# Level products of two units in two row halves, read-outs and masked copies by pairs, and new instruction orders in an RWKV layer

## The chip, the cores and the metric

One core of a Trainium2 chip runs the whole kernel, in one launch. The metric is device time in microseconds (us) of that core; the profile is one execution taken by the hardware profiler. All data is float32. In the program an engine runs its own instruction list in order and waits for others by semaphores: PE is TensorE (matmul; the weight loads are listed as PEld), DVE is VectorE, ACT is ScalarE, POOL is GpSimd, and SP issues the DMA copies.

## The reference, cut to what matters

Input is 32 sequences of 128 tokens with 512 channels. Each goes through a layer norm, five token-shift mixes, the projections r, k, v, g and a decay w, a linear-attention recurrence with 32 heads of 16 channels, a group norm, an output projection, and a feed-forward part. The recurrence is what the change touches:

```python
def step(s, rkvw):
    r_t, k_t, v_t, w_t = rkvw
    a = k_t[:, :, :, None] * v_t[:, :, None, :]
    out = jnp.einsum('bhk,bhkd->bhd', r_t, u * a + s)
    return (a + w_t[:, :, :, None] * s, out)
xs = tuple((jnp.moveaxis(t, 1, 0) for t in (r, k, v, w)))
_, outs = jax.lax.scan(step, s0, xs)
```

`u` is a vector per head and channel (faaaa): the "bonus" of a token on itself.

## The kernel before, in words

**Blocks and steps.** Two sequences make a block; there are 16 blocks. The program is written out as steps -2 to 17, without a loop on the chip. In step i each piece of work runs for block i plus an offset that the table AHEAD (line 91) names: projections one block ahead, group norm and feed-forward one or two blocks behind. For each engine a list (PE_ORDER, ACT_ORDER, DVE_ORDER, POOL_ORDER, SP_ORDER, lines 101 to 112) gives the order of the pieces in a step; the first and the last steps have lists of their own (lines 120 to 147). Nothing is scheduled on the chip: an engine that waits holds all that follows in its list.

**The recurrence without a scan.** The 128 tokens are cut into two chunks of 64. Pairs of tokens inside a chunk are handled by *levels*: lags 1, 2 and 3 within groups of 4 tokens by elementwise products summed over a head (names hs_0, hs_1: one `headall` matmul for each 32x32 tile, line 1338), and longer lags by matrix products whose operands carry the products of decays (the chain on DVE, names chain0, chain0b, chain0c and chain1 to chain1c, lines 638 to 734; its counterpart for r on POOL, rch0 to rch1b, lines 497 to 535). A *unit* is one sequence of the block and one group of 128 channels, so 8 heads; a block has 8 units, numbered 0 to 7, four for each sequence.

**Level products, A0 to A7** (`levels`, line 1130). For a unit there are 24 short products (line 1148; the result has 4 to 28 rows, 8 heads times 4 columns) and 8 long ones (line 1155; 16 or 32 rows, 8 heads times 16 columns, 128 input rows). Their right-hand operand `rm` is block diagonal by head: SP copies r into it head by head, 8 copies for a unit (`mask`, M0 to M7, line 397). There are two `rm` buffers, one for even and one for odd units. The products go to the PSUM bank `at_ps`; ACT evicts it to `at` (`evict`, E0 to E7, line 973).

**Read-outs, V0 to V7** (`read_out`, line 1193). Eight products bring in the state before each chunk (lines 1205 and 1209, 128 input rows), and sixteen multiply the evicted `at` with v (line 1218, two row halves into two banks of `att_ps`).

**The second use of a bank.** `kv_ps` holds in turn: k of the first chunk turned to tokens (kt0, kt1, line 1160), the state that the first chunk leaves (kv0, kv1, line 1171; masked and added on DVE at lines 826 and 830), and the finished attention turned back to tokens (aT0, aT1, line 1183; evicted by ACT as att0, att1).

**The other banks.** `pairs` is four banks, used as two pairs in turn by the projections and mixes; `hs_0` and `hs_1` write all four. A piece on PE waits until the last reader of its pair is done (`readers_before`, line 353). Readers that matter here: DVE reads wv (line 881), wo (line 849) and g (line 812); ACT reads v (line 969) and rr (line 964).

**The bonus.** DVE writes r·u·k into the first 128 of 320 columns of `lag` (line 652), hs sums it with the lag 1 and lag 2 products in one matmul of 320 columns, and the result times v goes to `bonv` (line 799).

**Other names.** mixWV, mixKR and mixG are the mixes; z and decay the decay network; xT, yT, x2T, vt_0 and vt_1 are transposes; h is the first mixing product; wo is the output projection; kk, rr and wv are the feed-forward products; gn_sum to gn_scale the group norm; attb0 and attb1 the sum of read-outs and bonus on DVE; vtm0 and vtm1 ACT's copy of turned v; dec0 and dec1 ACT's decay of a state; F0, F1, S0, S1 the state loads into `kvs` and `s0`. A suffix .0 or .1 is one half of a piece; @0 and @1 are pieces of the last block by sequence.

Of the kernel before, what the change touches and what calls it, by code (L numbers as in the profile page):

```python
# [44 lines left out]
JOINT = {"mixWV": ("mixW", "mixV"), "mixKR": ("mixK", "mixR"), "mixKW": ("mixK", "mixW"), "mixR": ("mixR",),  # L45
# [12 lines left out]
 "v": 1,  # L58
# [39 lines left out]
    "kt0": 0, "kt1": 0, "kv0": 0, "kv1": 0, "F0": 1, "F1": 0, "dec0": 0, "dec1": 0, "attb1": -1, "attb0": 0, "aT1": -1, "aT0": 0}  # L98


PE_ORDER = ["kt0", "V7", "hs_0", "kv0", "A0", "mixWV", "aT1", "V0", "wv.0", "wv.1", "A1", "vt_1", "V1", "hs_1", "A2", "V2",
 "v.0", "v.1", "A3", "mixKR", "kt1", "V3", "z", "kv1", "k.0", "yT", "k.1", "decay", "A4", "mixG", "aT0", "r.0",
 "xT", "r.1", "A5", "V4", "wo.0", "wo.1", "g.0", "A6", "V5", "x2T", "g.1", "h", "A7", "V6", "vt_0", "kk.0",
 "kk.1", "rr.0", "rr.1"]
ACT_ORDER = ["kt0", "dec0", "E0", "att1", "E1", "vtm1", "E2", "gn_square", "gn_std", "v", "E3", "kt1", "z", "yT", "dec1",
 "k", "decay", "xT", "E4", "r", "E5", "E6", "x2T", "g", "h", "att0", "E7", "vtm0", "kk", "rr"]
DVE_ORDER = ["attb1", "hs_0", "kv0", "mixV", "mixW", "gn_sum", "chain1", "wv", "chain1b", "hs_1", "gn_var", "chain1c",
 "mixK", "gn_rec", "attb0", "ln1_stats", "mixR", "kv1", "ln1", "mixG", "xT", "wo", "ln2_stats", "ln2", "chain0",
 "x2T", "g", "xr", "chain0b", "chain0c"]
POOL_ORDER = ["hs_0", "bon0", "mixV", "gn_sub", "hs_1", "rch1", "rch1b", "mixW", "wv", "mixK", "gn_scale", "ln1_stats", "yT",  # L110
 "mixR", "mixG", "bon1", "ln2_stats", "rch0", "rch0b"]
# [8 lines left out]
PE_EDGE = {-1: ["mixKW", "mixR", "k.0", "k.1", "z", "decay", "r.0", "mixV", "r.1", "mixG", "v.0", "v.1", "g.0", "xT", "g.1",  # L120
      "h", "vt_0"],
    LAST: ["kt0", "V7", "kv0", "hs_0", "aT1", "A0", "wv.0", "vt_1", "wv.1", "A1", "V0", "V1", "hs_1", "A2", "A3", "kt1",
      "V2", "kv1", "yT", "V3", "A4", "aT0", "wo.0", "A5", "V4", "yT@0", "wo.1", "A6", "V5", "wo@0", "x2T", "V6",
      "x2T@0", "A7", "V7+", "kk.0", "aT1+", "kk.1", "kk@0", "rr.0", "yT@1", "rr.1", "rr@0"],
    LAST + 1: ["wo@1", "wv.0", "x2T@1", "wv.1", "kk@1", "wv@0", "rr@1", "wv@1"]}
ACT_EDGE = {-1: ["k", "z", "decay", "r", "v", "xT", "g", "h", "vtm0"],
    LAST: ["kt0", "dec0", "E0", "att1", "vtm1", "gn_square", "E1", "gn_std", "E2", "kt1", "dec1", "E3", "yT", "E4",
      "att0", "gn_square@0", "gn_std@0", "E5", "yT@0", "E6", "x2T", "E7", "x2T@0", "att1+", "gn_square@1", "kk",
      "gn_std@1", "kk@0", "yT@1", "rr@0", "rr"],
    LAST + 1: ["x2T@1", "kk@1", "rr@1"]}  # L130
# [1365 lines left out]
```

## Time and profile before

| | |
|---|---|
| median of 3 runs | 1507.39 us (1506.85 to 1512.62) |
| the profiled execution | 1505.76 us, span of its instructions 1504.0 us |
| TensorE clock granted in it | 0.994 |
| PE busy | 1438.4 us (96% of the span), 22954 matmul records |
| DVE, ACT, POOL busy | 909.6, 517.6, 599.2 us (60%, 34%, 40%) |
| DMA | 68.11 MB, 45 GB/s on average |

Busy time is the union of an engine's instructions; for PE their ends are modelled, so a row's length includes a tail of the last product that the next work overlaps. A float32 matmul appears as two records. From one step to the next the work repeats, so a step can be followed in one stretch of some 90 us; the rows shown further on are from the stretch that begins at 765.07 us, unless they say otherwise.

### The profile page before, as it was taken

To read this page: it belongs to the slowest core of one execution; us is meant where nothing else is said; L and a number is where in the kernel's file an instruction comes from. 1 tells how busy PE (TensorE), PEld (TensorE's weight loads), DVE (VectorE), ACT (ScalarE), POOL (GpSimd) and SP (SyncE) were. 2 spreads that over 40 slices of the span, in tenths; PEclk is the share of its full clock that TensorE was granted. 3 is DMA by queue.
4 is the path that set the end of the run, shared out by engine and by line. 5 is a ranking of instruction groups with operands and counts; after the bars stand their busy time and mean duration, and the time that the engine had idled before them with its cause. 6 is when DMAs were issued, how large, how long until landed. Compare 5 with 4: busy or idle time off the path is not lost.

```text
span 1504.0 us, 51989 instructions
## 1 busy us (share of the span) xinstructions
PE 1438.4 (96%) x22954; PEld 1071.4 (71%) x22954; DVE 909.6 (60%) x1990; ACT 517.6 (34%) x911; POOL 599.2 (40%) x528
## 2 busy tenths in 40 slices
PE   8998999999999999999999999999999999999898
PEld 7776876767777676876767777676876767777464
DVE  3667557664675657657574775656657564665542
ACT  1323433323333333432433333333423433332332
POOL 3353516235362433616235362433616235262421
PEclk9999999999999999999999999999999999999899
DMA  8011101011110111101011010111102011010110
GB/s 311 7 49 44 41 26 57 17 41 54 32 59 7 41 54 38 55 22 61 18 41 54 29 56 13 41 55 38 55 10 73 17 41 54 14 55 15 57 31 28
DMA packets 56448, 68.11 MB, mean 45 GB/s; under 512 B 23264, under 2 KB 40032, under 8 KB 55200
## 3 DMA queue, kind: packets, MB, share of 16 engines
q1 hardware_dynamic: 56224, 64.79, 13.9%
q8 instruction: 181, 2.97, 0.8%
q14 instruction: 43, 0.35, 0.1%
HBM read 43.75 MB, written 8.39 MB: 35 GB/s over the span
## 4 chain that ended last, share of the span: by engine, by line
PE 81%; DVE 9%; SPq 4%; issue 2%; DMA 2%; ACT 1%; POOL 1%; DVEq 0%; ACTq 0%; POOLq 0%
PE pairs L1227 31%; PE pairs L1246 20%; PE at_ps L1155 4%; PE pairs L1238 4%; SPq L404 3%; PE at_ps L1148 3%; DVE x L781 3%; PE pairs L1254 3%; PE pairs L1270 2%; PE att_ps L1218 2%; PE pairs L1293 2%; PE pairs L1338 1%; PE pairs L1311 1%; PE pairs L1305 1%; DVE sx L881 1%
## 5 line engine op out<-in xcount | busy, mean ns | idle before, releaser
L1227 PE MATMUL pairs<-x,wts 128*128 128x256 f32 x1760 | 397.0, 380 | 1.1 <-DVE lag L805 0.4
L1227 PEld LDWEIGHTS pairs<-x,wts 128*128 128x128 f32 x1760 | 328.4, 190 | 51.2 <-issue 7.1
L978 ACT ACTIVATE at<-at_ps 128x512 f32<-128x512 f32 x128 | 76.4, 597 | 381.5 <-PE at_ps L1155 190.3
L551 POOL TENSOR_TENSOR x<-x,xnT 128x1024 f32<-128x1024 f32 (+1 forms) x79 | 158.5, 2006 | 63.4 <-DVE x L781 63.4
L781 DVE SCALAR_TENSOR_TENSOR x<-pairs,vecs,sx 128x256 f32<-128x256 f32 x316 | 129.0, 474 | 82.2 <-PE pairs L1270 72.1
L561 POOL TENSOR_TENSOR bonv<-bonv,lag 128x256 f32<-128x256 f32 x32 | 27.1, 847 | 226.8 <-DVE lag L801 226.8
L1227 PE MATMUL pairs<-yT,wts 128*128 128x256 f32 x512 | 113.8, 380 | 3.1 <-POOL yT L551 1.9
L1155 PE MATMUL at_ps<-rm,kc 128*16 128x128 f32 (+1 forms) x2048 | 111.8, 276 | 3.9 <-issue 3.9
L1246 PE MATMUL pairs<-wts,cen 128*128 128x512 f32 x240 | 107.2, 598 | 4.5 <-DVE x L781 4.5
L1246 PE MATMUL pairs<-wts,yT 128*128 128x512 f32 x240 | 107.1, 599 | 0.5 <-POOL yT L588 0.5
L1227 PEld LDWEIGHTS pairs<-yT,wts 128*128 128x128 f32 x512 | 95.9, 190 | 16.1 <-issue 2.0
L1246 PE MATMUL pairs<-wts,sx 128*128 128x512 f32 x240 | 105.6, 592 | 0.0
L1148 PEld LDWEIGHTS at_ps<-rm,kc 128*8 128x8 f32 (+5 forms) x6144 | 67.6, 96 | 49.3 <-issue 34.7
L821 DVE TENSOR_TENSOR bonv<-att_ps,bonv 128x512 f32<-128x512 f32 x32 | 21.2, 663 | 129.5 <-PE att_ps L1218 129.5
L493 POOL TENSOR_TENSOR rstd<-mv,consts 128x2 f32<-128x2 f32 x31 | 6.1, 196 | 230.5 <-DVE mv L742 230.5
L1148 PE MATMUL at_ps<-rm,kc 128*8 128x32 f32 (+5 forms) x6144 | 84.2, 196 | 10.0 <-DMA rm<-rst 7.5
L849 DVE TENSOR_TENSOR x<-pairs,x 128x1024 f32<-128x1024 f32 x15 | 18.4, 1225 | 114.5 <-PE pairs L1246 114.5
L1246 PEld LDWEIGHTS pairs<-wts,cen 128*128 128x128 f32 x240 | 44.3, 190 | 56.5 <-issue 49.9
L1155 PEld LDWEIGHTS at_ps<-rm,kc 128*16 128x16 f32 (+1 forms) x2048 | 77.2, 103 | 6.4 <-issue 6.0
L1246 PEld LDWEIGHTS pairs<-wts,sx 128*128 128x128 f32 x240 | 45.4, 190 | 50.5 <-issue 49.7
L1246 PEld LDWEIGHTS pairs<-wts,yT 128*128 128x128 f32 x240 | 44.3, 190 | 51.7 <-issue 50.4
L1218 PE MATMUL att_ps<-at,vtm 64*32 64x64 f32 x4096 | 59.5, 224 | 8.9 <-ACT at L978 8.4
(198 smaller groups left out, 2621.0 us busy)
## 6 DMA issues: line engine op xcount, KB each, us to landing
rm<-rst SPq DMA_DIRECT2D x1024, 12.0 KB, 1.8
xu<-in_x SPq DMA_DIRECT2D x16, 512.0 KB
wts<-in_wts SPq DMA_DIRECT2D x8, 1024.0 KB, 14.0
kvs<-in_s SPq DMA_DIRECT2D x32, 256.0 KB, 2.9
s<-in_s SPq DMA_DIRECT2D x32, 256.0 KB, 3.8
x<-in_x SPq DMA_DIRECT2D x15, 512.0 KB, 4.9
out<-sx SPq DMA_DIRECT2D x15, 512.0 KB, 3.0
prev<-in_prev SPq DMA_DIRECT2D x32, 4.0 KB, 3.6
```

The costliest lines, as they stand in the source:

```text
L404: sp.dma_start(rm[p][S * h:S * (h + 1), h, :], rst[S * h:S * (h + 1), b, g, R16C:R64A])\
L551: gp.tensor_tensor(t, t, old, ALU.add).then_inc(x5_ready, 1)
L781: last = ve.scalar_tensor_tensor(seqs(mixed(name, a), g), ps[:, :, g * L:(g + 1) * L], vecs[:, vec, g:g + 1], seqs(sx, g), ALU.add, ALU.mult)
L978: ac.activation(at[:, :, :], at_ps[:, :].rearrange("p (h t) -> p h t", h=HG), ACT.Copy)\
L1148: pe.matmul(out[32 * quad:32 * quad + m, :, col:col + 4], kc4[b][:, g, hi - m:hi], rm[p][:, :, cr:cr + 4], start=True, stop=True)
L1155: last = pe.matmul(out[64 * c + lo:64 * c + lo + m, :, 16 * s:16 * s + 16], kc16[b][:, g, first:first + m], rm[p][:, :, cr:cr + 16], start ...
L1218: last = pe.matmul(o[to:to + 32, c, quad, :], vtm[b][rows_, first:first + 32], at[rows_, h, :], start=False, stop=(g == G - 1), skip_group ...
L1227: last = pe.matmul(ps[:, g // 2, TB * (g % 2):TB * (g % 2 + 1)], wts[:, m, k, g * P:(g + 1) * P], source[:, k, :], start=(k == 0), stop=(k ...
L1238: last = pe.matmul(ps[:, 0, TB * g:TB * (g + 1)], wts[:, WK, k, g * P:(g + 1) * P], source[:, k, :], start=(k == 0 and g == 0), stop=(k == ...
L1246: last = pe.matmul(ps[:, b, :], source[:, k, b * L:(b + 1) * L], wts[:, m, k, :], start=(k == 0), stop=(k == G - 1))
L1254: last = pe.transpose(ps[:, g // 2, n:n + L], source(g, b), ident[:, :])
L1270: last = pe.matmul(bank(name, i)[:, b, g * L:(g + 1) * L], maa2[b][lo:lo + MAA, g * P:(g + 1) * P], h1[lo:lo + MAA, b * L:(b + 1) * L], st ...
```

## The change

1. `levels` takes two units of a sequence (L0 to L3 in place of A0 to A7). The second unit's products go to `kv_ps`. The short products are unchanged, one unit after the other. Each long product is cut by input rows: heads 0 to 3 need rows 0 to 63, heads 4 to 7 need rows 64 to 127. First run the upper half of one unit and the lower half of the other, then the opposite halves; in between PE waits until the first set is complete.
2. The state products of the pair are taken out of the read-out and put between the two sets (`states`); for L0 they are a piece of their own, T0. The read-outs V0 to V2 hold the rest for two units; V3p is the last pair's, in the next step.
3. `kv_ps` has to be zero before its level products: DVE clears it after kv0 and kv1, and once more in a new piece zero1 after att1.
4. Masked copies take two units in one copy: 8 for a pair (M0, M2, M4, M6), 24 KB each, into one pair of buffers in place of two alternating ones, so a pair's copies wait until the pair before has been used.
5. The bonus goes to `bonv` in place of `lag`; hs has two matmuls for each tile (128 and 192 columns) in place of one (320).
6. `at` has two buffers. rr runs a step later (in the list it heads the next step). All orders are new.

```diff
-    "wv": -2, "hs_0": 0, "hs_1": 0, "vt_1": 0, "yT": -1, "wo": -1, "x2T": -1, "kk": -1, "rr": -1,
+    "wv": -2, "hs_0": 0, "hs_1": 0, "vt_1": 0, "yT": -1, "wo": -1, "x2T": -1, "kk": -1, "rr": -2,
...
+PE_ORDER = ["rr.0", "kt0", "rr.1", "kv0", "V3p", "hs_0", "L0", "mixWV", "aT1", "T0", "V0", "wv.0", "wv.1", "hs_1", "L1",
+ "v.0", "vt_1", "v.1", "V1", "mixKR", "kt1", "z", "kv1", "k.0", "yT", "k.1", "L2", "decay", "V2", "mixG", "r.0",
+ "xT", "r.1", "wo.0", "L3", "wo.1", "aT0", "g.0", "x2T", "g.1", "h", "vt_0", "kk.0", "kk.1"]
+ACT_ORDER = ["kt0", "dec0", "rr", "E0", "E1", "att1", "E2", "vtm1", "E3", "gn_square", "gn_std", "v", "kt1", "z", "dec1",
+ "yT", "k", "E4", "E5", "decay", "xT", "r", "E6", "E7", "x2T", "g", "h", "att0", "vtm0", "kk"]
+DVE_ORDER = ["kv0", "hs_0", "attb1", "mixV", "mixW", "zero1", "chain1", "wv", "gn_sum", "hs_1", "chain1b", "gn_var",
+ "chain1c", "gn_rec", "mixK", "ln1_stats", "attb0", "mixR", "kv1", "ln1", "mixG", "xT", "wo", "ln2_stats",
+ "ln2", "chain0", "x2T", "g", "xr", "chain0b", "chain0c"]
+POOL_ORDER = ["hs_0", "bon0", "mixV", "rch1", "gn_sub", "mixW", "rch1b", "mixK", "ln1_stats", "gn_scale", "hs_1", "bon1",
+ "mixR", "wv", "yT", "mixG", "ln2_stats", "rch0", "rch0b"]
+SP_ORDER = ["F1", "x", "S0", "M2", "S1", "M4", "F0", "M6", "out", "x2", "M0"]
...
-                b, g, p = n // G, n % G, n % 2
-                if blk.past(UNITS, n - 1):
-                    sp.wait_ge(levels_done, blk.count(UNITS, n - 1))
+                b, g = n // G, n % G
+                if blk.past(UNITS, n):
+                    sp.wait_ge(levels_done, blk.count(UNITS, n))
...
-                    sp.dma_start(rm[p][S * h:S * (h + 1), h, :], rst[S * h:S * (h + 1), b, g, R16C:R64A])\
-                      .then_inc(rm_in[p], 16)
+                    sp.dma_start(rmp[S * h:S * (h + 1), :, h, :], rst[S * h:S * (h + 1), b, g:g + 2, R16C:R64A])\
+                      .then_inc(rm_in, 16)
...
                     ve.tensor_tensor(kvs[b][:, :], kv_ps[:, :], kvs[b][:, :], ALU.add).then_inc(kvs_ready, 1)
+                    ve.wait_ge(kvs_ready, a.count(2, b + 1))
+                    ve.memset(kv_ps[:, :], 0.0).then_inc(zeroed, 1)
+                elif name == "zero1":
+                    ve.wait_ge(at_ready, a.count(UNITS, 2))
+                    if a.past(2, 0):
+                        ve.wait_ge(att_ready, a.count(2, 0))
+                    ve.memset(kv_ps[:, :], 0.0).then_inc(zeroed, 1)
...
+            def long_products(b, parts):
+
                 for s, lo, m in ((1, 0, 16), (3, 32, 16), (2, 0, 32), (3, 0, 32)):
                     for c in range(2):
                         first = REC16 * c + END16[s] - 16 * s + lo
-                        cr = r16 + 48 * c + 16 * (s - 1)
-                        last = pe.matmul(out[64 * c + lo:64 * c + lo + m, :, 16 * s:16 * s + 16],
-                                         kc16[b][:, g, first:first + m], rm[p][:, :, cr:cr + 16],
-                                         start=True, stop=True)
-                last.then_inc(levels_done, 1)
+                        cr = 48 * c + 16 * (s - 1)
+                        for g, p, out, rows_, heads in parts:
+                            last = pe.matmul(out[64 * c + lo:64 * c + lo + m, heads, 16 * s:16 * s + 16],
+                                             kc16[b][rows_, g, first:first + m], rm[p][rows_, heads, cr:cr + 16],
+                                             start=True, stop=True)
+                return last
+
+            def levels(at_, q):
+
+                b, g = q // 2, 2 * (q % 2)
+                if g == 0:
+                    pe.wait_ge(kchain, at_.count(2 * NK, NK * (b + 1)))
+                pe.wait_ge(rm_in, at_.count(16 * HG * UNITS // 2, 16 * HG * (q + 1)))
+                if at_.past(UNITS, 2 * q):
+                    pe.wait_ge(at_ready, at_.count(UNITS, 2 * q))
+                pe.wait_ge(zeroed, at_.count(3, min(q, 2) + 1))
+                x, y = [ps[:, :].rearrange("p (h t) -> p h t", h=HG) for ps in (at_ps, kv_ps)]
+                upper, lower = (slice(0, 64), slice(0, 4)), (slice(64, P), slice(4, 8))
+                short_products(b, g, 0, x)
+                short_products(b, g + 1, 1, y)
+                long_products(b, ((g, 0, x) + upper, (g + 1, 1, y) + lower)).then_inc(upper_done, 1)
+                if q:
+                    states(at_, 2 * q)
+                    states(at_, 2 * q + 1)
+                pe.wait_ge(upper_done, at_.count(G, q + 1))
+                long_products(b, ((g, 0, x) + lower, (g + 1, 1, y) + upper)).then_inc(levels_done, 2)
...
             def turn_att(at_, b):
 
                 pe.wait_ge(attT_ready, at_.count(2, b + 1))
-                pe.wait_ge(kvs_ready, min(at_.count(2, b + 2), 2 * NBLK))
...
+                pe.wait_ge(at_ready, min(at_.count(UNITS, UNITS + 2 * b), UNITS * NBLK))
...
-                            last = pe.matmul(pairs[to:to + 32, quad, 0:LAGW], headall[rows_, rows_], lag[rows_, g, :],
+                            pe.matmul(pairs[to:to + 32, quad, 0:L], headall[rows_, rows_], bonv[b][rows_, g, :],
+                                      start=True, stop=True)
+                            last = pe.matmul(pairs[to:to + 32, quad, L:L + LAGW], headall[rows_, rows_], lag[rows_, g, :],
                                              start=True, stop=True)
```

## Rows read from the trace of the kernel before

**Rows 1.** Windows, ten steps: length; busy PE, PEld, DVE, ACT, POOL; clock, DMA share.

```profile
403.56:1307.83 904.27, 882.04 (x14242) 655.16 (x14240) 566.53 (x1230) 321.47 (x560) 372.17 (x320) 1.00 0.13 40
```

**Rows 2.** Timeline of PE: A3, mixKR, kt1, V3, z (start, length, work [idle before]).

```profile
793.09 0.57 PE L1148 MATMUL at_ps<-rm,kc 128*4 128x32 f32 x46
793.50 0.83 PE L1155 MATMUL at_ps<-rm,kc 128*16 128x128 f32 x15
794.28 1.17 PE L1270 MATMUL pairs<-h,maa 32*128 32x128 f32 x32
795.38 0.66 PE L1168 MATMUL kv_ps<-ident,k 128*128 128x128 f32 x4
795.97 0.32 PE L1205 MATMUL att_ps<-rst,s 128*32 128x64 f32 x8
...
796.33 0.46 PE L1218 MATMUL att_ps<-at,vtm 64*32 64x64 f32 x32
797.22 1.09 PE L1311 MATMUL pairs<-x,dec 128*64 128x128 f32 x16 [0.43 <-DVE x L781]
```

**Rows 3.** Timeline of PE: g.0, then A6 with V5 directly behind it, then x2T.

```profile
827.13 3.62 PE L1227 MATMUL pairs<-x,wts 128*128 128x256 f32 x16
830.68 0.57 PE L1148 MATMUL at_ps<-rm,kc 128*4 128x32 f32 x46
...
832.46 1.09 PE L1254 MATMUL pairs<-ident,cen 128*128 128x128 f32 x8
```

**Rows 4.** Groups by line and shape, PE: busy us, mean ns of one, idle before.

```profile
L1218 PE MATMUL att_ps<-at,vtm 64*32 64x64 f32 x4096 | 59.5, 224 | 8.9 <-ACT at L978 8.4 <-issue 0.5
```

**Rows 5.** Timeline of PE: end of h, with short products of A7 among it.

```profile
838.72 0.74 PE L1298 MATMUL pairs<-xu,maa 128*32 128x128 f32 x10
839.19 0.23 PE L1148 MATMUL at_ps<-rm,kc 128*4 128x32 f32 x4
839.29 0.39 PE L1298 MATMUL pairs<-xu,maa 128*32 128x128 f32 x4
```

**Rows 6.** Timeline of PE and of ACT: hs_0, and ACT's read of rr before it.

```profile
766.39 0.85 PE L1338 MATMUL pairs<-lag,headall 32*32 32x320 f32 x32
765.27 1.03 ACT L964 ACTIVATE sx<-pairs 128x1024 f32<-128x1024 f32 x1 [4.75 <-PE pairs L1246]
```

**Rows 7.** DVE: its mask of kv_ps in the timeline; the program's only PSUM clear.

```profile
768.93 0.69 DVE L826 TENSOR_TENSOR kv_ps<-kv_ps,headall 128x512 f32<-128x512 f32 x1
L634 DVE MEMSET at_ps<- x1: 485/485/485, 1.0 to 1.0; 128x512 f32 x1
```

**Rows 8.** Page, DMA issues (KB each, us to landing); timeline of SP: one unit's masked copies.

```profile
s<-in_s SPq DMA_DIRECT2D x32, 256.0 KB, 3.8
766.96 5.97 SPq L404 DMA_DIRECT2D rm<-rst  x8
```

**Rows 9.** Timeline of PE and of DVE: first work after wv.1, and DVE's read of wv.

```profile
779.57 0.57 PE L1148 MATMUL at_ps<-rm,kc 128*4 128x32 f32 x46
779.67 1.23 DVE L881 TENSOR_TENSOR sx<-pairs,sx 128x1024 f32<-128x1024 f32 x1 [1.18 <-PE pairs L1246]
```

**Rows 10.** Timeline of DVE: gn_var, last of chain1c; first and last of chain0c.

```profile
785.98 1.22 DVE L840 TENSOR_REDUCE gsum<-yT 128x64 f32<-128x1024 f32 x1 [0.33 <-ACT yT L1057]
...
791.02 0.61 DVE L734 COPY k<-kT 128x64 f32<-128x64 f32 x1
...
845.21 0.79 DVE L711 TENSOR_TENSOR du<-cu 128x8 f32<-128x8 f32 x1
...
847.72 0.62 DVE L734 COPY k<-kT 128x64 f32<-128x64 f32 x1
```

**Rows 11.** Timeline of DVE: ln2, and DVE's read of g.

```profile
831.26 1.00 DVE L746 TENSOR_SCALAR cen<-x,mv,rstd 128x512 f32<-128x512 f32 x2 [1.10 <-POOL rstd L495]
...
839.36 1.21 DVE L812 TENSOR_TENSOR gT<-pairs,x 128x1024 f32<-128x1024 f32 x1
```

**Rows 12.** Timeline of PE in the last step: a level product behind its masked copies.

```profile
1419.08 0.57 PE L1148 MATMUL at_ps<-rm,kc 128*4 128x32 f32 x46 [3.23 <-DMA rm<-rst]
```

More of the change, by code:

```diff
@@ L44 @@
          "mixG": (MG, 2, 1, 4)}
[L45 removed]
+JOINT = {"mixWV": ("mixW", "mixV"), "mixKR": ("mixK", "mixR"), "mixKW": ("mixK", "mixW"), "mixR": ("mixR",), "mixK": ("mixK",),
          "mixV": ("mixV",)}
@@ L57 @@
  "vt_1": 1,
- "v": 1,
+ "v": 0,
  "mixK": 1,
@@ L97 @@
     "x": 2, "out": -2, "x2": -1, "xr": -1, "vtm1": 0, "vtm0": 1, "bon1": 0, "bon0": 0,
[L98 to L111, printed above, removed]
@@ L112 @@
-SP_ORDER = ["x", "S0", "M1", "F1", "M2", "M3", "out", "x2", "S1", "M4", "M5", "F0", "M6", "M7", "M0"]
+    "zero1": 0, "kt0": 0, "kt1": 0, "kv0": 0, "kv1": 0, "F0": 1, "F1": 0, "dec0": 0, "dec1": 0, "attb1": -1, "attb0": 0, "aT1": -1, "aT0": 0}
+PE_ORDER = ["rr.0", "kt0", "rr.1", "kv0", "V3p", "hs_0", "L0", "mixWV", "aT1", "T0", "V0", "wv.0", "wv.1", "hs_1", "L1",
+ "v.0", "vt_1", "v.1", "V1", "mixKR", "kt1", "z", "kv1", "k.0", "yT", "k.1", "L2", "decay", "V2", "mixG", "r.0",
+ "xT", "r.1", "wo.0", "L3", "wo.1", "aT0", "g.0", "x2T", "g.1", "h", "vt_0", "kk.0", "kk.1"]
@@ L119 @@
         "ln2", "x2T", "kk", "rr", "wv")
-PE_EDGE = {-1: ["mixKW", "mixR", "k.0", "k.1", "z", "decay", "r.0", "mixV", "r.1", "mixG", "v.0", "v.1", "g.0", "xT", "g.1",
+PE_EDGE = {-1: ["mixKW", "mixR", "k.0", "z", "k.1", "decay", "r.0", "mixV", "r.1", "mixG", "v.0", "v.1", "g.0", "xT", "g.1",
       "h", "vt_0"],
[L122 to L130, printed above, removed]
-DVE_EDGE = {-1: ["mixK", "mixW", "mixR", "ln1_stats", "ln1", "mixV", "mixG", "chain0", "chain0b", "chain0c", "xT", "g"],
-    0: ["hs_0", "kv0", "chain1", "mixV", "mixW", "hs_1", "chain1b", "chain1c", "mixK", "mixR", "ln1_stats", "attb0",
-      "ln1", "kv1", "mixG", "xT", "chain0", "chain0b", "chain0c", "g"],
-    LAST: ["attb1", "kv0", "hs_0", "gn_sum", "chain1", "wv", "gn_var", "chain1b", "gn_rec", "chain1c", "hs_1", "kv1",
-      "attb0", "gn_sum@0", "gn_var@0", "gn_rec@0", "wo", "ln2_stats", "ln2", "wo@0", "ln2_stats@0", "ln2@0", "x2T",
-      "attb1+", "xr", "x2T@0", "gn_sum@1", "gn_var@1", "gn_rec@1"],
+    LAST: ["V3p", "hs_0", "kt0", "kv0", "rr.0", "rr.1", "L0", "vt_1", "T0", "aT1", "wv.0", "wv.1", "hs_1", "L1", "V0",
+      "kt1", "kv1", "V1", "yT", "L2", "wo.0", "L3", "V2", "aT0", "wo.1", "yT@0", "wo@0", "x2T", "x2T@0", "V3",
+      "kk.0", "aT1+", "kk.1", "kk@0", "yT@1", "rr@0"],
```

102 lines of the change are left out of this document (57 added, 45 removed).

## The prediction

> **What bounds the kernel now.** I read the busy time over ten steps first: they take 904.27 us, 90.43 each, and PE is busy for 882.04 of them, 88.20 a step, at a granted clock of 1.00 (the 2.4 GHz level); DVE has 566.53 and POOL 372.17 [rows 1]. The reader is to see that only 2.2 us of a step are left on PE. Then the timeline of PE: one piece starts as the last ends, and the gaps are short, as the 0.43 us before z, which waits for DVE to read the mixes [rows 2]. So PE's work sets the time, and whatever makes PE wait adds to it. The change touches both: it takes work from PE, and its new order moves away pieces that stood between a piece and the reader it waits for. I sum the two per step, then multiply.
>
> **PE's work.** A level product alone takes 794.28 - 793.09 = 1.19 us (short products 0.41, long ones 0.78), a read-out alone 0.82 (state products 0.36 to the start of the rest) [rows 2]; with the read-out directly behind, both take 1.78 [rows 3]. A step has four units apart and four joined: 4 x 2.01 + 4 x 1.78 = 15.2 us.
>
> Afterwards: the nearest row for a half is the rest of a read-out, also 16 products of 64 columns on 64 rows. It takes 0.46, of which 0.22 is the last one's tail [rows 2, 4], so 0.24 for four records on each of eight tiles. A half puts six records on its busiest tile: 0.36. A unit's eight state products put four records on each of four tiles, so 0.24 too; the 0.12 that the 0.36 above leaves is the pause when the row height changes. L1 to L3: short 0.82, two halves 0.72, states of two units 0.48, four pauses 0.48, together 2.50. L0 has no states between and waits 0.2 for its own last product: 1.98. T0 0.60. V0 to V3p: two rests and a pause, 0.60 each. Sum 1.98 + 7.50 + 0.60 + 2.40 = 12.5: **2.7 us saved**.
>
> hs has the same columns in twice the instructions. Nothing can be gained; if the second matmul of a tile held up the next tile, sixteen first ones would come one after the other. In the trace a tile's queue does not hold up others: four short products start at 839.19, before the last four records of h, which stand ahead of them in the program [rows 5]. So I take 0.15 each on hs's 0.85 [rows 6], 0.3 a step. PE's work: 88.2 - 2.7 + 0.3 = **85.8**.
>
> **New waits on PE, in the order of the list.**
> - hs_0 needs ACT's read of rr, 1.03 long; before, hs_0 began as it ended [rows 6]. Between rr.1 and hs_0 stay kv0 (some 0.4, as 24 short products take 0.41) and V3p, 1.0 in all, and the read starts 0.1 to 0.2 late: **0.3**.
> - L0 needs kv_ps cleared. Behind kv0 DVE masks (0.69), adds (the same shape) and clears (0.49) [rows 7], with signals 2.2; PE has V3p, the wait and hs_0, 1.9: **0.3**. The clears themselves and zero1 are on DVE, which has room on average [rows 1]; hs_0 and attb1, queued behind, are ready before mixWV asks.
> - aT1 and V2 need two evictions, each half a 1024-column pass of 1.03, behind a mix or decay of 1.10: **0.1** each.
> - T0 needs S0's load. SP issues F1, x and prev ahead of it, now only after V3p; an issue takes 0.75 (5.97 for eight), the load lands 3.8 later [rows 8]: 6.0, against 5.4 of PE's work. With x's 512 KB in the same engines it could be 1.5, with quicker issues 0. I take **0.5**. The masked copies are half as many, and a pair's 6 us fit between one L and the next, so buffering one pair costs nothing in mid-program; POOL's pieces hs_1, bon1 and wv move back, but yT, behind them, is still ahead of wo.
> - hs_1 stands directly behind wv.1 and writes the banks that DVE must first read. The read ends at 780.90, 1.33 after wv.1 [rows 9]; A1 filled that before: **1.33**.
> - z. From the start of hs_1, PE has 1.00 + 2.50 + 3.55 + 0.59 + 3.55 + 0.60 + 1.10 + 0.59 = 13.5 to the end of kt1 (half a projection 3.55 [rows 3], a set of four transposes 0.59). The other path: vt_1 ends at 7.6; ACT then does vtm1, E3 and gn_square, 2.1 (by columns, from the 1.03); then DVE gn_var and chain1c. Before, from gn_var to the end of chain1c took 791.63 - 785.98 = 5.65; chain0c, with POOL quieter, 848.34 - 845.21 = 3.13, with gn_var 4.35 [rows 10]. So kt1's input is there at 14.1 to 15.4, and z needs mixK read, 1.84 more by the time from mixKR's end to z [rows 2]: a wait of 2.5 to 3.8. If that chain were early, kt1 alone would cover 0.59 of the 1.84, and mixKR would wait 0.5 for ACT's read of v behind V1: 1.75. I take **2.7**, near the lower end of the chain, since POOL has done most of its r products by then.
> - x2T needs ln2, which ended 5.13 after wo.1 (832.26 - 827.13) [rows 3, 11]. Ahead of it stand aT0 and g.0, 4.1; A6 and V5 are gone: **1.05**.
> - kk needs DVE's read of g, over 8.1 after x2T began (840.57 - 832.46); h ended 7.2 after that start (839.68, [rows 5]), vt_0 adds 0.59: **0.35**.
> - Of today's 2.2 I keep **0.5** that has no cause here.
>
> Sum 7.2. A step is 85.8 + 7.2 = 93.0, 2.6 longer. Thirteen steps (2 to 14) have all of it: +34. In the last step PE waits 3.2 for masked copies [rows 12], which become half as many: -3. Profiled execution 1505.8 + 31 = 1537; the median of runs stands 1.6 above the profiled one: **1538 us**. With the waits at their low ends (5.2: 1.33, 1.75, 1.05, 0.35, 0.3 and 0.4) it is 1512; with the chain at 3.8, S0 at 1.5 and hs 0.25 dearer each, 1570.
>
> The Trainium skill (TensorEngine Tiling (Array Packing), Performance Considerations, Instruction Overhead) speaks against the halves: a matmul has some 60 cycles of overhead, so a dimension that is already small should not be cut. An estimate by it, 64 records at 25 ns (60 cycles at 2.4 GHz), is 1.6 us for a pair's long products, about what they take now, and the sum would be that of the third rival. The trace disagrees: 32 records of 64 columns took 0.46 in all.
>
> **Rivals.**
> 1. *No change, 1512.* The waits are at their low ends: E3 and gn_square are not late for DVE, S0 is in time. For it: DVE is busy only 63% of the time. Against: the chain behind hs_1 is nearly without slack. 15%.
> 2. *Faster, 1478.* Tiles of different height and columns run into each other at L1 to L3: the pauses go, and states run beside halves, as joined units save 0.23 today. Level products and read-outs would take 9.9 (short 3.3, halves 2.9, states and rests 1.9 each), 5.3 saved. It decides from a saving of 1.9 under the waits: 5.3 against 7.2, 3.3 against 5.2. With 5.2 the step is 88.4, -2.0; 13 steps and the end -29. Against: rests started only a pause behind the states. 20%.
> 3. *The halves don't run side by side, 1583:* each set costs a unit's old 0.79, +0.86 for each L, 3.4 a step more than forecast, +45. Against: rows 4. 8%.
> 4. *The split hs runs in order, 1616:* sixteen first matmuls at 0.24 (four records of 64 columns' worth) make 3.8 where 0.85 stood, +6 a step, +78. Against: rows 5. 6%. The Trainium skill (TensorE: Matmul & The Clock Gate, What overlaps and what doesn't) has matmuls start and end strictly in program order, which would be this case; the trace disagrees, with four starting 0.1 us ahead of earlier ones.
>
> **How the numbers follow.** The forecast has 51%, with 1512 to 1570 as its own range. No difference under 0.5% (7.5 us) can be told from no change. Faster is rival 2: 20%. Same is rival 1: 15%. Slower is the rest: 65%. The range, 1490 to 1580, leaves out the better part of rival 2, rival 4 and some of rival 3.
>
> **What would show it.** PE busy 85 to 87 a step, but idle 6 to 8, ten steps taking 930; L0 to L3 2.0 to 2.6 each with the long products at half their time; gaps of 1.3 before hs_1 (for DVE line 881's work) and 1 before x2T (for ln2), and 2 to 3 in all at mixKR, kt1 and z; hs 1.0. I am wrong if hs_1 and x2T show no gaps, if level products and read-outs take under 10 us a step, or if hs takes over 2.

## The result and the profile after

The median after is 1703.98 us (4 runs, 1702.36 to 1712.33) against 1507.57 of before beside it: ratio 1.131, 95% interval 1.126 to 1.135, slower. I had forecast slower, 1538 us and at most 1580; the change costs over six times the 31 us that I gave it.

The same ten steps as in [rows 1], window of the kernel after (columns as there):

```profile
440.95:1461.97 1021.02, 909.77 (x16161) 679.75 (x16160) 563.58 (x1260) 319.18 (x560) 379.02 (x320) 0.97 0.12 36
```

A step takes 102.1 us, not 90.4. PE is idle for 111.3 us of the ten steps (22.2 before) and is also busy for 27.7 more. DVE, ACT and POOL have the work they had. What PE waited for in this window (engine, line, what ended it: us in sum, times, longest):

```profile
PE at_ps L1160 <- issue: 14.3, 8, 3.3
PE kv_ps L1160 <- issue: 14.2, 8, 3.1
PE pairs L1371 <- issue: 13.6, 10, 1.4
PE pairs L1287 <- DVE cen L749: 12.4, 10, 1.4
PE pairs L1344 <- DVE x L784: 12.2, 10, 1.2
PE kv_ps L1149 <- issue: 9.1, 6, 2.2
PE pairs L1303 <- issue: 8.8, 10, 2.5
PE pairs L1379 <- ACT hg L1004: 7.7, 10, 0.8
PE at_ps L1149 <- issue: 4.7, 6, 1.3
```

Two kinds stand side by side. Some occur ten times in ten steps, always as long: hs_1 (L1371), x2T (L1287), z (L1344), vt_0 (L1379). These are waits for readers, and I had most of them. The row of hs_1 says "issue", but DVE's read of wv (L889 now) ends at 874.55, just before hs_1 begins, as [rows 9] made me expect:

```profile
873.32 1.23 DVE L889 TENSOR_TENSOR sx<-pairs,sx 128x1024 f32<-128x1024 f32 x1 [2.99 <-PE pairs L1279]
...
874.64 0.48 PE L1371 MATMUL pairs<-bonv,headall 32*32 32x128 f32 x14 [1.36 <-issue]
```

The others have no releaser, vary from nothing to 3.3 us, and stand in the middle of the small products. One front stretch on PE's timeline (start, length, work, idle before):

```profile
852.44 0.84 PE L1251 MATMUL att_ps<-at,vtm 64*32 64x64 f32 x64
853.39 0.48 PE L1371 MATMUL pairs<-bonv,headall 32*32 32x128 f32 x14
...
854.99 0.25 PE L1149 MATMUL at_ps<-rmp,kc 128*4 128x32 f32 x9
855.77 0.49 PE L1149 MATMUL at_ps<-rmp,kc 128*8 128x32 f32 x37 [0.53 <-issue]
...
860.61 0.28 PE L1160 MATMUL at_ps<-rmp,kc 64*16 64x64 f32 x1 [3.08 <-issue]
...
861.22 2.09 PE L1303 MATMUL pairs<-h,maa 32*128 32x128 f32 x32
863.24 1.11 PE L1218 MATMUL kv_ps<-ident,bonv 128*128 128x128 f32 x4
...
927.32 0.60 PE L1218 MATMUL kv_ps<-ident,bonv 128*128 128x128 f32 x4
```

hs takes 1.60 (853.39 to 854.99), where [rows 6] had 0.85. L0 stops among its short products, and for 3.08 us among its long ones. Behind that the same four transposes take 1.11 that take 0.60 further on. The windows of this stretch show why (columns as in [rows 1]):

```profile
853.40:860.60 7.20, 3.52 (x201) 2.58 (x201) 3.39 (x6) 0.00 (x0) 2.42 (x3) 0.86 0.49 152
860.60:866.00 5.40, 5.39 (x155) 4.50 (x155) 2.60 (x7) 1.68 (x3) 0.86 (x1) 0.55 0.10 25
866.00:874.60 8.60, 7.28 (x39) 3.01 (x21) 5.47 (x14) 0.00 (x0) 2.89 (x3) 1.00 0.05 11
```

PE was idle for half of the first window; in the second the granted clock is 0.55, nearly all of it at the 1.2 GHz level. In all ten steps before, the clock was 1.00 [rows 1].

### The profile page after: what moved, and what is told of

Read it like the earlier page. It is cut to its first block, busy times and chain, and to the rows that moved or that the text cites. A ratio compares the mean times of both kernels' runs of the same rounds, so it can differ in the third digit from the quotient of the medians.

```text
span 1702.0 us, 57618 instructions
## 1 busy us (share of the span) xinstructions
PE 1493.4 (88%) x26026; PEld 1117.9 (66%) x26026; DVE 909.3 (53%) x2038; ACT 514.4 (30%) x911; POOL 609.1 (36%) x528
## 3 DMA queue, kind: packets, MB, share of 16 engines
q8 instruction: 205, 3.36, 0.8%
## 4 chain that ended last, share of the span: by engine, by line
PE 74%; DVE 11%; issue 8%; ACT 3%; POOL 2%; DMA 1%; SPq 1%; DVEq 0%; ACTq 0%; POOLq 0%
PE pairs L1260 22%; PE pairs L1279 18%; PE pairs L1271 3%; PE at_ps L1160 3%; PE pairs L1287 3%; PE att_ps L1251 2%; PE at_ps L1149 2%; PE pairs L1373 2%; PE kv_ps L1149 2%; DVE x L784 2%; PE pairs L1303 2%; PE pairs L1326 2%; PE att_ps L1233 2%; PE pairs L1371 1%; DVE bst L741 1%
## 5 line engine op out<-in xcount | busy, mean ns | idle before, releaser
L1260 PE MATMUL pairs<-x,wts 128*128 128x256 f32 x1760 | 406.3, 385 | 2.5 <-issue 1.3
L987 ACT ACTIVATE at<-at_ps 128x512 f32<-128x512 f32 x64 | 38.2, 598 | 458.6 <-PE kv_ps L1160 448.3
L1260 PE MATMUL pairs<-yT,wts 128*128 128x256 f32 x512 | 118.0, 389 | 5.8 <-DVE gT L813 3.3
L1279 PE MATMUL pairs<-wts,yT 128*128 128x512 f32 x240 | 112.3, 612 | 1.3 <-issue 1.3
L1160 PE MATMUL kv_ps<-rmp,kc 64*16 64x64 f32 (+1 forms) x2048 | 78.7, 233 | 21.0 <-issue 21.0
L1160 PE MATMUL at_ps<-rmp,kc 64*16 64x64 f32 (+1 forms) x2048 | 78.2, 233 | 21.4 <-issue 20.1
L857 DVE TENSOR_TENSOR x<-pairs,x 128x1024 f32<-128x1024 f32 x15 | 18.4, 1225 | 126.5 <-PE pairs L1279 126.5
L533 POOL TENSOR_TENSOR rst<-rT,du 128x256 f32<-128x256 f32 x64 | 50.0, 799 | 92.1 <-DVE du L722 92.1
L827 DVE TENSOR_TENSOR kv_ps<-kv_ps,headall 128x512 f32<-128x512 f32 x32 | 22.2, 694 | 105.5 <-PE kv_ps L1209 105.4
L1160 PEld LDWEIGHTS at_ps<-rmp,kc 64*16 64x16 f32 (+1 forms) x2048 | 52.0, 105 | 32.4 <-issue 21.3
L504 POOL TENSOR_TENSOR rT<-rT,t 128x256 f32<-128x256 f32 x32 | 23.6, 739 | 134.6 <-DVE lag L671 134.6
```

Source lines behind the costliest of these rows:

```text
L533: gp.tensor_tensor(rst[:, b, :, col:col + 64].rearrange("p g (l q) -> p g l q", l=4), parts[:, :, c, :, :], carryover[:, :, c, 0:4].unsque ...
L987: ac.activation(at[n % 2][:, :, :], ps[:, :].rearrange("p (h t) -> p h t", h=HG), ACT.Copy)\
L1160: last = pe.matmul(out[64 * c + lo:64 * c + lo + m, heads, 16 * s:16 * s + 16], kc16[b][rows_, g, first:first + m], rm[p][rows_, heads, cr ...
L1260: last = pe.matmul(ps[:, g // 2, TB * (g % 2):TB * (g % 2 + 1)], wts[:, m, k, g * P:(g + 1) * P], source[:, k, :], start=(k == 0), stop=(k ...
L1279: last = pe.matmul(ps[:, b, :], source[:, k, b * L:(b + 1) * L], wts[:, m, k, :], start=(k == 0), stop=(k == G - 1))
```

## Theories

The page of after has one more row that I had passed over, among the DMA queues (packets, MB, share of 16 engines):

```profile
q8 instruction: 205, 3.36, 0.8%
```

3.36 MB in 205 packets is 16 KB a packet. The page lists 26026 matmul and 26026 weight-load records for PE, so this looks like PE's own program: 256 instructions of 64 bytes in a packet. The count bears it out: in every kernel of this study the packets are the number of PE's records (matmuls, loads, waits) divided by 256 and rounded down, as 181 for 46530 in before and 205 for 52642 in after. **Supply theory:** PE's program comes in blocks of 256 instructions, and a run of small products uses a block up before the next is there. The place where one block ends and the next begins is called a *limit* below. **Rival:** the idle time belongs to the new pieces (row halves, two banks, new waits), or the time is a matter of work and order, as I had summed it.

To test this beyond single rows I numbered all records of PE in the trace (matmuls, loads, waits) and divided the number at which an idle time of over 0.06 us ends by 256. In after, 43 idle times in the ten steps leave the same rest, 193 to within one; the waits for readers leave all kinds of rests. In the table, "at limits" is the idle time with that rest, "other" the rest of the idle time; "1.2 GHz" is the time for which the granted clock was at that level. All are us in ten steps (from kt0 of the fifth step to kt0 of the fifteenth).

| kernel | ten steps | PE busy | at limits | other | 1.2 GHz |
|---|---|---|---|---|---|
| before | 904.3 | 882.0 | 5.4 | 16.8 | 0 |
| after | 1021.0 | 909.8 | 58.9 | 52.4 | 64.9 |
| whole long products (e2) | 993.6 | 908.2 | 32.5 | 52.9 | 37.5 |
| first new order (e3) | 1041.8 | 924.3 | 36.3 | 81.2 | 68.3 |
| second new order (e7) | 1044.4 | 923.0 | 63.0 | 58.4 | 81.9 |
| hs by kind (e6) | 1023.4 | 904.8 | 62.1 | 56.5 | 78.5 |
| limits moved, a (e8) | 996.1 | 902.4 | 40.7 | 53.0 | 44.4 |
| limits moved, b (e9) | 1077.6 | 951.6 | 73.4 | 52.6 | 143.4 |
| dense probe in before (e1) | 1041.6 | 965.4 | 60.9 | 15.3 | 112.6 |
| spread probe (e5) | 973.7 | 924.5 | 35.9 | 13.2 | 10.2 |
| long products, dense (e11) | 961.7 | 939.8 | 6.1 | 15.8 | 3.4 |
| before, hs split (e4) | 922.7 | 899.3 | 9.3 | 14.1 | 3.4 |
| before, split by kind (e10) | 925.0 | 891.7 | 19.2 | 14.0 | 6.8 |
| before, padded (e12) | 975.9 | 938.7 | 3.6 | 33.6 | 0 |

## Experiments

### A dense run in the kernel before

In `levels` of before, for A4 alone:

```diff
-                for odd in range(2):
+                for again in range(1 + (step_ if n == 4 and 2 <= step_ <= 13 else 0)):
+                    for odd in range(2):
...
```

> The kernel before, with the 24 short products of the fifth unit (A4) written out i more times in step i, for i from 2 to 13 (the same values again, 90 more sets in all). Supply theory (PE runs out of instructions in a dense run of small products; after, the loads that fill PE's queue came no closer than 3.5 to 4.4 us for 256 instructions, and gaps began after some 900 instructions in 7 us, so a reserve of some 450): a set is 96 instructions, so from 6 to 8 sets on a further set costs 1.3 to 1.6 us and not 0.41; some +70 us, idle time of PE inside these runs with no engine as its cause, and a lower clock behind it. Rival (the idle time in after is a matter of the row halves, the two banks or the new waits): 90 x 0.41 = +37 us, no gap over 0.3 us inside the runs.

Measured (one run): 1647.85 us against 1509.82, +138. The longest run (step 13), PE's timeline:

```profile
1382.22 2.04 PE L1149 MATMUL at_ps<-rm,kc 128*4 128x32 f32 x178
1386.49 1.26 PE L1149 MATMUL at_ps<-rm,kc 128*24 128x32 f32 x128 [2.23 <-issue]
1390.52 1.92 PE L1149 MATMUL at_ps<-rm,kc 128*12 128x32 f32 x128 [2.77 <-issue]
1394.27 1.89 PE L1149 MATMUL at_ps<-rm,kc 128*4 128x32 f32 x128 [1.83 <-issue]
1397.74 1.65 PE L1149 MATMUL at_ps<-rm,kc 128*24 128x32 f32 x108 [1.58 <-issue]
```

The reader should see the count: exactly 128 matmuls (with as many loads: 256 instructions) between one stop and the next, and starts 4.03, 3.75 and 3.47 us apart. The queue's row of the same stretch, 1382 to 1400, and the windows of the run and of what follows:

```profile
q8 instruction: 5, 0.08, 2.0%
```

```profile
1382.20:1399.30 17.10, 8.69 (x678) 7.98 (x680) 2.56 (x2) 2.68 (x6) 2.28 (x1) 0.71 0.10 24
1399.30:1405.00 5.70, 5.70 (x47) 4.82 (x37) 1.57 (x4) 0.00 (x0) 0.00 (x0) 0.50 0.04 12
```

Five packets: one for each block that PE entered. The clock falls to 1.2 GHz during the stops and stays there behind the run. Neither halves, nor two banks, nor a wait of the change are in this kernel, so the rival falls. My +70 was too small for two reasons. I gave PE a reserve of 450 instructions, but the next load begins only when PE enters a block: by the trace's records of the queue one began at 1388.13, 1.6 us after PE had gone on at 1386.49, ended at 1389.05, and PE went on again at 1390.52. Over the whole trace one stop of over 0.3 us follows another at the very next limit 17 times, and PE then went on 3.47 to 4.29 us after it last had. So a block whose instructions take less than some 3.5 to 4.3 us loses the difference. And I left out the lower clock: 112.6 us at 1.2 GHz in these ten steps, none in before.

### The same products, spread; and longer products, dense

The same 90 sets in A1 and A3 to A6, at most two more in one place; and in another kernel 90 more sets of A4's eight *long* products, as dense as the first probe's.

```diff
-                for odd in range(2):
+                more = {3: 2, 4: 1, 5: 2, 6: 2, 1: int(step_ >= 8)}.get(n, 0) if 2 <= step_ <= 13 else 0
+                for again in range(1 + more):
+                    for odd in range(2):
...
```

```diff
-                for s, lo, m in ((1, 0, 16), (3, 32, 16), (2, 0, 32), (3, 0, 32)):
+                for again in range(1 + (step_ if n == 4 and 2 <= step_ <= 13 else 0)):
+                    for s, lo, m in ((1, 0, 16), (3, 32, 16), (2, 0, 32), (3, 0, 32)):
...
```

> The kernel before with the same 90 more sets of 24 short products as the dense probe, in the same steps 2 to 13, but spread: two more each in A3, A5 and A6, one more in A4, and in steps 8 to 13 one more in A1. Same instructions in sum, none of them in a run of over some 400. Supply theory: +37 us of work and at most a load's rest here and there, 1545 to 1560, clock 0.98 or more. Rival (the added instructions cost what they cost in the dense probe wherever they stand, 138 / 90 = 1.5 us a set): 1648.

> The kernel before with the eight long products of A4, not the short ones, written out i more times in steps 2 to 13: 90 more sets of 32 instructions of 0.78 us. Supply theory: 256 such instructions take 6.2 us, longer than the 3.5 to 4.3 that a block needs, so no idle time inside the runs and the higher clock: 90 x 0.78 = +70 us, 1580 (half of what 90 sets of short products cost, though PE's work in them is twice as long). Rival (a long run of any small products gets idle time and the lower clock): +70 of work and some 60 to 80 on top, 1640 or more.

Measured (one run each): 1596.28 against 1515.56, +81; and 1564.88 against 1511.88, +53. The windows of their ten steps, in this order:

```profile
425.34:1399.00 973.66, 924.53 (x17889) 692.10 (x17888) 559.94 (x1230) 321.39 (x560) 364.25 (x320) 0.99 0.13 38
```

```profile
405.26:1366.96 961.70, 939.77 (x15601) 711.52 (x15600) 566.92 (x1230) 321.47 (x560) 372.26 (x320) 1.00 0.13 38
```

Spreading saves 57 of 138, not the 90 to 100 that I expected: 35.9 us at limits are left. Two sets beside a unit's own are 288 instructions of short products, more than a block, which would explain it; which blocks stopped was not taken apart. The long products are the clean half of the pair. The longest run, thirteen sets more, is 9.34 us without a stop:

```profile
1310.96 9.34 PE L1156 MATMUL at_ps<-rm,kc 128*16 128x128 f32 x223
```

At limits there are 6.1 us, as in before. The added work is longer than in the first probe: fourteen sets in a row take 9.27 us here (1310.96 to 1320.23), 0.66 each, so 90 some 60 us against 90 x 0.41 = 37. Yet the time grew by 85 us less: what costs is not a dense run but a block that is short in time. My 1580 had 0.78 a set, the length of a set that stands alone.

### After, with the long products whole

```diff
+                every = (slice(0, P), slice(0, HG))
...
-                long_products(b, ((g, 0, x) + upper, (g + 1, 1, y) + lower)).then_inc(upper_done, 1)
+                long_products(b, ((g, 0, x) + every,)).then_inc(upper_done, 1)
...
-                long_products(b, ((g, 0, x) + lower, (g + 1, 1, y) + upper)).then_inc(levels_done, 2)
+                long_products(b, ((g + 1, 1, y) + every,)).then_inc(levels_done, 2)
```

> The kernel after, with the long products not cut by rows: first all eight of unit x on 128 rows, then, behind the states, all eight of unit y. Work theory (what counts is the columns that pass PE, as in my sum): 0.78 in place of 0.36 for each set, +0.84 for each L, +3.4 a step, +45 us, so 1750. Supply theory: 256 instructions a step fewer, one load of 3.5 to 4.4 us, which pays for the longer products: 1690 to 1715, with less idle time on the long products' line.

Measured: 1666.1 us, ratio 1.104 (1.096 to 1.112), 38 us faster than after, more than either theory gave. In the table the ten steps are 27.4 us shorter, idle time at limits is 26.4 less, and the other idle time is the same to 0.5. PE's busy time did not grow (with half of its time at 1.2 GHz taken off, it grew by 1.1 a step, not by 3.4). L3 without a stop, first in this kernel and then in after (the last row is the piece behind it):

```profile
897.75 0.57 PE L1149 MATMUL at_ps<-rmp,kc 128*4 128x32 f32 x46
...
898.55 0.72 PE L1160 MATMUL at_ps<-rmp,kc 128*16 128x128 f32 x13
899.01 0.26 PE L1233 MATMUL att_ps<-rst,s 128*32 128x64 f32 x2
...
900.41 3.70 PE L1279 MATMUL pairs<-wts,yT 128*128 128x512 f32 x8
```

```profile
818.05 0.57 PE L1149 MATMUL at_ps<-rmp,kc 128*4 128x32 f32 x46
...
819.29 0.22 PE L1160 MATMUL kv_ps<-rmp,kc 64*32 64x64 f32 x1
819.44 0.32 PE L1233 MATMUL att_ps<-rst,s 128*32 128x64 f32 x8
...
820.48 3.70 PE L1279 MATMUL pairs<-wts,yT 128*128 128x512 f32 x8
```

Whole: 2.66 us. In halves: 2.43. All clean L2 and L3 of the two traces agree: 2.67 whole (26 pieces), 2.42 in halves (17 pieces). With the full row height the states start at 899.01, while the long products that began at 898.55 run on to 899.27; with halves the states begin 0.15 us after the last half product has started (819.29 to 819.44), where the half products themselves start some 0.01 apart. So the halves save 0.25 at L2 and L3, not the 0.84 that I took, and more at L0, which has no states between its sets: its long products take 1.07 in halves and 1.66 whole at the shortest. L1 never ran without a stop; with 0 to 0.25 for it that is 1.1 to 1.3 a step in all, near what PE's busy time says. But the halves add 256 instructions a step, and these cost some three times as much: 2.6 a step at limits, and 1.3 of lower clock (PE busy for 58.7 us at 1.2 GHz in after, 33.5 here; half of the difference).

### Two other orders on PE

The list of after, and what each order has in its place (names that stay are left out):

```diff
-"rr.0", "kt0", "rr.1", "kv0", "V3p", "hs_0", "L0", "mixWV", "aT1", "T0", "V0", "wv.0", "wv.1", "hs_1", "L1",
+"V3p", "rr.0", "kt0", "rr.1", "kv0", "hs_0", "L0", "mixWV", "aT1", "wv.0", "T0", "V0", "wv.1", "L1", "hs_1",
...
-"kv1", "k.0", "yT", "k.1", "L2", "decay", "V2", "mixG", "r.0",
+"k.0", "kv1", "yT", "k.1", "L2", "decay", "mixG", "r.0", "V2",
...
-"aT0", "g.0",
+"g.0", "aT0",
```

```diff
-"mixWV", "aT1", "T0", "V0", "wv.0", "wv.1", "hs_1", "L1",
+"mixWV", "aT1", "wv.0", "T0", "wv.1", "V0", "hs_1", "L1",
...
-"L2", "decay", "V2", "mixG", "r.0",
+"L2", "decay", "mixG", "r.0", "V2",
```

> The kernel after, with another order on PE alone, of pieces that do not use the pairs of banks: V3p ahead of rr.0, T0 and V0 between wv.0 and wv.1, L1 ahead of hs_1, kv1 behind k.0, V2 behind r.0, aT0 behind g.0. Same instructions. Supply theory: the dense runs are broken by long projections, so half of the 5.3 us a step without a cause goes, and with it part of the time at the lower clock; the 1.33 before hs_1 goes too: 1.33 + 2.6 + 1 a step, some -65 us, 1640. Rival (only the waits for readers can be moved by an order): -1.33 a step, 1685, idle time without a cause unchanged.

> The kernel after with three pieces moved on PE, none ahead of a piece on which DVE's chains wait: T0 between wv.0 and wv.1, V0 into the wait between wv.1 and hs_1, V2 behind r.0. Same instructions. Supply theory: the front run is 190 instructions shorter and the run at L2 128; about 1 us a step less idle time without a cause, and 0.6 less wait before hs_1: 1.6 a step, 1680. Rival (order does not matter to that idle time): only the 0.6, 1695.

Measured: 1735.39, ratio 1.150 (1.146 to 1.155), and 1733.25, ratio 1.143 (1.135 to 1.152): both slower than after, so both totals missed. The first did what the supply theory says of its own term: 58.9 at limits became 36.3. But the moves opened new waits for readers, 28.9 us more:

```profile
PE pairs L1260 <- DVE lag L806: 17.3, 10, 1.8
...
PE pairs L1279 <- DVE x L784: 8.9, 10, 1.2
...
PE pairs L1260 <- ACT w L1011: 5.8, 10, 0.6
```

v.0 stood directly behind hs_1, wv.0 behind the mixes, r.0 behind the decay. Each piece that I moved was somebody's cover. The second order filled hs_1's wait (13.6 became 5.8), opened the last two of these three, and left the limits at 63.0: the front run was 190 instructions shorter, but that did not make its blocks long enough. PE was also busy for 13 to 15 us more in both. The lower clock accounts for some 8 of it in the second order (PE busy for 74.4 us at 1.2 GHz, 58.7 in after; half of the difference) and for 3 in the first; the rest stays open.

### The limits moved, nothing else

Waits that are always met, in kk (two written waits become one instruction), so that a step of after has 3328 instructions (13 blocks) in place of 3269; the two kernels differ in 118 such waits in step 2 alone:

```diff
+SPARE = {i: [8, 8, 8, 8, 8, 8, 8, 8, 8, 8, 8, 6, 6, 6, 6, 6] for i in range(2, LAST)}
+SPARE[2] = [6, 6, 6, 6, 6, 6, 6, 6, 4, 4, 4, 4, 4, 4, 4, 4]
...
+                        for _ in range(spare[4 * g + k] if spare else 0):
+                            pe.wait_ge(setup, 12)
```

> The kernel after with 59 waits that are always met added to kk in steps 2 to 14 (40 in step 2), so that a step has 3328 PE instructions, 13 times 256, in place of 3269: the limits of the blocks of 256 then fall at the same places in every step. Here kt0 stands where it stood by chance in the step of after that took 98.7 us (163 past a limit, counted over the trace's records). Nothing else is changed. Supply theory: steps 3 to 14 take some 98.7 in place of the mean of 102.1, -41 us, 1660 to 1670. Rival (the idle time belongs to the pieces, not to the limits): as after, 1704, or up to 20 more for the waits, and no difference to the next run.

> The same with 158 waits in step 2 in place of 40, 59 in the steps behind it, so that kt0 stands where it stood in the slowest step of after (25 past a limit, 106.0 us). Supply theory: +3.9 in each of 12 steps, 1750, so 85 us above the run before it with the same work, order and number of instructions in these steps. Rival: no difference to the run before it.

Measured: 1672.92, ratio 1.107 (1.100 to 1.114), and 1777.61, ratio 1.177 (1.171 to 1.182): 3 us above the range that I gave the first, 28 above the 1750 of the second. The same pieces in the same order with the same work are 105 us apart, by where the limits fall. What PE waited for in the ten steps of each:

```profile
PE at_ps L1164 <- issue: 18.0, 10, 2.1
PE pairs L1377 <- issue: 13.6, 10, 1.4
PE pairs L1356 <- issue: 12.6, 10, 1.4
```

```profile
PE pairs L1309 <- issue: 26.5, 20, 3.0
PE kv_ps L1164 <- issue: 24.0, 20, 2.1
PE at_ps L1153 <- issue: 20.1, 19, 1.6
PE pairs L1377 <- issue: 13.6, 10, 1.4
```

The stops no longer wander: 10 or 20 times in ten steps at one line (L1377 is hs_1's wait for its reader, the same in both). Between the two, the limits differ by 32.7 us, the other idle time by 0.4, and PE's busy time by 49.2: with the limits at the wrong places 143.4 us pass at 1.2 GHz, and PE is busy for 128.4 of them (41.2 of 44.4 in the first), so half of the difference, 43.6, is work that took twice as long. Here the lower clock costs more than the stops that stand ahead of it.

### hs alone

Part 5 alone in before; in after, and then in before with part 5, the loops of hs changed over (all 128-column products first, then all of 192). The first is part 5 as the change's own diff has it; the loops:

```diff
-                    for quad in range(4):
-                        rows_ = slice(32 * quad, 32 * quad + 32)
-                        for g in range(G):
+                    for to_, source in ((slice(0, L), bonv[b]), (slice(L, L + LAGW), lag)):
+                        for quad in range(4):
+                            rows_ = slice(32 * quad, 32 * quad + 32)
+                            for g in range(G):
...
+                                last = pe.matmul(pairs[to:to + 32, quad, to_], headall[rows_, rows_],
+                                                 source[rows_, g, :], start=True, stop=True)
```

> The kernel before with part 5 alone: the bonus in bonv, hs as two matmuls for each tile (128 and 192 columns). As forecast: +0.15 for each hs, +0.3 a step, 1511. By the length that hs has in after (1.6 us where 0.85 stood): +0.75 each, +1.5 a step, +21, 1528. Supply theory: 128 instructions more a step, in a run (V7, hs_0, kv0, A0, mixWV, aT1, V0) that is already dense in before, so above the 1528 by what gaps appear there, up to 1.8 a step (half a load): 1528 to 1555.

> The kernel after with the two loops of hs changed over: first the 128 columns of all sixteen tiles, then the 192 columns of all sixteen, in place of both for one tile and then for the next. Same instructions. Order theory (a tile's second product waits for its first and holds up the tiles that stand behind it in the program; that is why hs takes 1.59 and not 0.78): about 1.0 each, 1.2 a step less, some -16 us, 1687. Rival (64 records cost 25 ns each wherever they stand): 1.59 as before, 1704.

> The kernel before with part 5 alone, and the two loops of hs changed over (first the 128 columns of all tiles, then the 192). In after the changed loops took hs from 1.59 to 1.21 and gave no time. Supply theory: there the run was short of instructions, so that less work gave more idle time; in the order of before, where idle time of that kind is 0.9 a step, it must show: 2 x 0.38 a step less than with part 5 alone, -11 us, 1520. Rival (the length of hs does not matter to the end): 1531.

Measured: 1530.98, ratio 1.015 (1.011 to 1.019); 1711.27, ratio 1.129 (1.121 to 1.136), as after; 1532.13, ratio 1.015 (1.011 to 1.018). The split alone costs 21 us, 17.3 of its 18.4 in ten steps as busy time of PE: 0.86 for each hs, where I had 0.15. Sixty-four records took 1.59 us, 25 ns each. By kind, an undisturbed hs took 1.09 in both kernels. So order was more than half of the 0.81 on top of 0.78, as the order theory has it: in the changed kernel's loops a tile's second pair of records stands directly behind its first and holds up the tiles behind it. In neither kernel did this give time. In before PE was busy 7.6 us less in ten steps and idle 9.9 more at limits. In after (median of hs 1.21) PE had some 10 us less to do, 5.0 by its busy time and 4.8 that the lower clock took; against that stand the 4.8, 3.2 more at limits, and a wait that after does not have, at L0 for DVE's clear of `kv_ps`:

```profile
PE at_ps L1149 <- DVE kv_ps L833: 3.4, 9, 0.4
```

Where supply is the limit, quicker work is longer waiting; my -11 us took the run of before for free of that.

### Padding before

The same means in before, in kk and rr (170 instructions in step 2, 185 in the steps behind it):

```diff
+SPARE = {i: [14, 12, 12, 12, 12, 12, 12, 12, 12, 12, 12, 12, 12, 12, 12, 12] for i in range(2, LAST)}
+SPARE_R = {i: [22, 22, 22, 22, 22, 22, 22, 22] for i in range(2, LAST)}
+SPARE_R[2] = [20, 18, 18, 18, 18, 18, 18, 18]
```

> The kernel before with waits that are always met added in the long projections kk and rr: 170 in step 2 and 185 in steps 3 to 14, so that a step has 3072 PE instructions, 12 times 256, in place of 2887, and kt0 stands where it stood in a step of before that took 89.88 us without idle time of this kind (218 past a limit). Supply theory: 89.88 in place of the mean 90.43 in 12 steps, -6.6 us, ratio 0.996, if the waits are hidden behind the projections' products (up to 11 waits of 0.05 us for a product of 0.9 us). Rival (the waits are not hidden, or the 0.5 us a step have another cause): 1.000 to 1.02.

Measured: 1598.17, ratio 1.057 (1.055 to 1.059), outside both forecasts. The waits are not hidden. kk, 7.07 us in before, on its timeline:

```profile
884.68 10.77 PE L1234 MATMUL pairs<-yT,wts 128*128 128x256 f32 x32 [0.30 <-issue]
```

Six wait instructions for a product of 0.44 us are too many. The three or four for each product in e8 were not quite hidden either: kk took 7.35 there, 0.3 a step more. No kernel of this study beats before.

## Why the prediction was wrong

The step that failed is one sentence: **"Of today's 2.2 I keep 0.5 that has no cause here."** I took idle time without a releaser for a constant of the kernel. It is a price for each block of 256 instructions that PE passes in under 3.5 to 4.3 us. Before had 5.4 us of it in ten steps, with its small pieces between long projections; after has 58.9. There V3p, hs_0, L0, mixWV, aT1, T0 and V0 stand in one run, and the halves and the split hs add 256 and 128 instructions a step. The halves' part is measured, 26.4 (e2); that the run in front makes much of the rest is argued: e3 broke it up and had 22.6 less, e7 shortened it and had 4.1 more.

My 93.0 a step against the measured 102.1, term by term:

- *Limits:* 5.9 a step, not 0.5: +5.4. Shown by e1, e2, e8 and e9.
- *Clock:* not in my sum at all. PE was busy for 58.7 of the 64.9 us at 1.2 GHz; half of that is 2.9 a step.
- *hs:* 0.3 in my sum, 1.7 measured by e4: +1.4. From [rows 5] I took it that a tile's queue holds up no others; for hs in this order it does (e10: 0.50 of each 0.81). The 6 us of the fourth rival did not come.
- *Level products and read-outs:* 2.7 saved in my sum. PE is busy for 27.7 more in ten steps, of which the clock is some 29 and hs 17; that leaves 1.9 saved: +0.8. An undisturbed L2 or L3 is 2.42 (2.50 forecast), the halves run side by side, and the third rival falls. With a stop inside, at the higher clock, most took 2.63 to 2.72 besides the stop. At 0.2 for each of 43 stops in ten steps that is 0.9 a step, an estimate, and about the 0.8 that is missing.
- *Waits for readers:* 6.7 in my sum without the 0.5, 5.2 measured: -1.5. hs_1 1.36 (1.33 forecast), x2T 1.24 (1.05), z 1.22 and mixKR some 0.46, so the low end of that chain. vt_0's 0.77 for ACT (L1004) was not foreseen. The waits at hs_0, L0, T0 and kk did not come: PE was late itself. The one at L0 (0.3 forecast) was there, 0.37 long, as soon as hs was shorter (e6).

5.4 + 2.9 + 1.4 + 0.8 - 1.5 = 9.0 of the 9.1. Outside these steps my sum had nothing for the first two and -3 for the end. Steps 0 and 1 are 17.6 us longer, and from the last kt0 on the program takes 135.3 in place of 107.5, though the wait for masked copies fell there from 4.3 to 2.3 (by 2, I had 3). In that stretch the rr of one block has moved to the end (7.1), 9.1 us are idle without a releaser, and the clock is 0.86 (0.95 before); the rest was not taken apart.

The direction was right for a reason that holds: 5.2 of waits a step where there were 1.7, with 0.2 less work, is 3.3 a step or some 43 us in thirteen steps without any limit or clock. The range failed since no rival of mine had a cause outside the engines and the reader waits. Worked again from the same rows, three small figures of mine differ: x2T's term is 0.99 (not 1.05), kk's 0.30 (not 0.35), and the four terms of rival 2 add up to 10.0 (not 9.9). Nothing hangs on them.

The Trainium skill (Runtime: NRT & Kernel Launch, Instruction fetch mechanics) says that the stream is refilled in blocks of 16 KiB, 256 instructions, while PE executes, and that crossing a limit is mostly hidden; the trace agrees on the block, and disagrees on the rest with 58.9 us in ten steps; by it my 0.5 for that idle time would have stood. It also gives PE 2048 instructions of room; in the probe's longest run the stops came at every limit, 256 instructions apart. The Trainium skill (Advanced Engine Details and Errata, ISA Cache) warns of lines of 256 instructions and only two of them, and the probe agrees: stops every 256, with one block loaded ahead.
